# Three of four normalisations from VectorE to ScalarE, and the LayerNorm ahead of the attention product folded into its sum

## What was changed

The normalisations g, m and b become a ScalarE activation with scale rstd and bias -mean * rstd; GpSimd computes the bias (`shift`) behind each power. Normalisation a is left out as an instruction: x2 itself is transposed and multiplied with the attention, and x3 becomes product * rstd + x2c, where x2c = x2 - mean * rstd is made on GpSimd. The product with norm_w goes to GpSimd and is taken of y ahead of its scale; the scale yrms is applied in the sum x2. The semaphores of the B and C loads are split by even and odd batches. The table WHEN has a new order for all engines, of which the first lines are shown.

```diff
-        "g_rstd": ((0, 9, 30, 46),), "du": ((1, 18, 42, 75),),
+        "g_rstd": ((0, 1, 8, 40),), "du": ((2, 20, 43, 77),),
...
@@ -433,11 +438,18 @@
                 wait(pool, ready, b, k)
                 nc.gpsimd.tensor_tensor(dst, src, neg_half[:, 0:src.shape[-1]], ALU.pow).then_inc(done.sem, 1)
 
+            def shift(dst, mean, rstd):
+                return nc.gpsimd.tensor_scalar(dst, mean, rstd, -1.0, ALU.mult, ALU.mult)
+
             def slot(at):
 
                 if (b := at("g_rstd")) is not None:
                     wait(pool, zn_done, b - 1)
                     rsqrt(grstd[:, :], gve[:, :], g_ve, b, None, g_rstd)
+                    wait(pool, g_rstd, b)
+                    for h in range(H):
+                        i = shift(gshift[:, h:h + 1], gmv[:, h, 0:1], grstd[:, h:h + 1])
+                    i.then_inc(g_shift.sem, 1)
                 if (b := at("du")) is not None:
                     wait(pool, delta_done, b)
                     wait(pool, u_done, b)
...
@@ -469,11 +481,14 @@
                 if (j := at("m_rstd")) is not None:
                     wait(pool, xn1_done, j - 1)
                     rsqrt(mrstd[:, :], mve[:, :], m_ve, j, None, m_rstd)
+                    wait(pool, m_rstd, j)
+                    shift(mshift[:, :], mmv[:, 0:1], mrstd[:, :]).then_inc(m_shift.sem, 1)
                 if (j := at("xn1b")) is not None:
                     if j == 0:
                         pool.wait_ge(late_in, 16)
                     wait(pool, xn1_done, j)
                     wait(pool, ynw_done, j - 2)
+                    wait(pool, yss_done, j - 2)
                     nc.gpsimd.tensor_tensor(xn1b[:, j % 2], xn1[:, :], cst["proj_b"], ALU.add).then_inc(xn1b_done.sem, 1)
                 if (j := at("gden")) is not None:
 
@@ -499,16 +514,26 @@
                     wait(pool, combT_mm, j - 1)
                     nc.gpsimd.tensor_tensor(wdiag[:, :, :], ident.unsqueeze(1).to_broadcast([P, E, P]),
                                             whalf[:, j % 2, :].unsqueeze(2).to_broadcast([P, E, P]), ALU.mult).then_inc(wdiag_done.sem, 1)
+                if (j := at("ynw")) is not None:
+                    wait(pool, yv_done, j)
+                    wait(pool, x2_done, j - 1)
+                    nc.gpsimd.tensor_tensor(ynw[:, :], xn1b[:, j % 2], cst["norm_w"], ALU.mult).then_inc(ynw_done.sem, 1)
                 if (j := at("yrms")) is not None:
-                    wait(pool, ynw_done, j - 1)
+                    wait(pool, x2_done, j - 1)
                     rsqrt(yrms[:, :], yve[:, :], yve_done, j, None, yrms_done)
                 if (j := at("a_rstd")) is not None:
-                    wait(pool, xn2_done, j - 1)
+                    wait(pool, x3_done, j - 1)
                     rsqrt(arstd[:, :], ave[:, :], a_ve, j, None, a_rstd)
+                    wait(pool, a_rstd, j)
+                    shift(ashift[:, :], amv[:, 0:1], arstd[:, :]).then_inc(a_shift.sem, 1)
+                    wait(pool, a_shift, j)
+                    nc.gpsimd.tensor_scalar(x2c[:, :], x2[:, :], 1.0, ashift[:, :], ALU.mult, ALU.add).then_inc(x2c_done.sem, 1)
 
                 if (j := at("b_rstd")) is not None:
                     wait(pool, xn3_done, j - 1)
                     rsqrt(brstd[:, :], bve[:, :], b_ve, j, None, b_rstd)
+                    wait(pool, b_rstd, j)
+                    shift(bshift[:, :], bmv[:, 0:1], brstd[:, :]).then_inc(b_shift.sem, 1)
 
             pool.wait_ge(zeroed, 1)
             run("pool", slot)
@@ -607,6 +632,23 @@
                     fn(eth[:, c], hE[(c + 1) % 2][:, :], ACT.Tanh, scale=0.5).then_inc(eth_done.sem, 1)
 
 
+                if (b := at("zn")) is not None:
+                    if b == 0:
+                        act.wait_ge(x_in, 16)
+                    wait(act, g_shift, b)
+                    wait(act, zT_done, b - 1)
+                    for h in range(H):
+                        i = fn(zn[:, h], xin[:, b, h], ACT.Identity, scale=grstd[:, h:h + 1], bias=gshift[:, h:h + 1])
+                    i.then_inc(zn_done.sem, 1)
+                if (j := at("xn1")) is not None:
+                    wait(act, m_shift, j)
+                    wait(act, xn1b_done, j - 1)
+                    wait(act, xn1T_mm, j - 1)
+                    fn(xn1[:, :], x1[:, j // H % 2, j % H], ACT.Identity, scale=mrstd[:, :], bias=mshift[:, :]).then_inc(xn1_done.sem, 1)
+                if (j := at("xn3")) is not None:
+                    wait(act, b_shift, j)
+                    wait(act, xn3T_mm, j - 1)
+                    fn(xn3[:, :], x3[:, j % 2], ACT.Identity, scale=brstd[:, :], bias=bshift[:, :]).then_inc(xn3_done.sem, 1)
                 if (j := at("xh")) is not None:
                     wait(act, xn1T_mm, j)
                     wait(act, expert_mm, j - 1)
@@ -704,10 +746,6 @@
                 wait(dve, s_mv, j)
                 v.tensor_scalar(ve[:, :], mv[:, 1:2], 1e-5, None, ALU.add).then_inc(s_ve.sem, 1)
 
-            def normalize_unit(dst, src, mv, rstd, s_rstd, j, done):
-                wait(dve, s_rstd, j)
-                v.tensor_scalar(dst, src, mv[:, 0:1], rstd[:, :], ALU.subtract, ALU.mult).then_inc(done.sem, 1)
-
             def weighted_silu(j, c):
                 wait(dve, eth_done, j, c + 1)
                 v.scalar_tensor_tensor(eg[:, c], eth[:, c], 1.0, hE[(c + 1) % 2][:, :], ALU.add, ALU.mult).then_inc(eg_done.sem, 1)
@@ -724,26 +762,18 @@
                 wait(dve, s_mv, b, k)
                 v.tensor_scalar(ve, mv[:, :, 1], eps, None, ALU.add).then_inc(s_ve.sem, 1)
 
-            def normalize(dst, src, mv, rstd, s_rstd, b, k, done):
-                wait(dve, s_rstd, b, k)
-                for h in range(H):
-                    i = v.tensor_scalar(dst[:, h], src[:, h], mv[:, h, 0:1], rstd[:, h:h + 1], ALU.subtract, ALU.mult)
-                i.then_inc(done.sem, 1)
-
             def slot(at):
 
                 if (b := at("g_stats")) is not None:
                     if b == 0:
                         dve.wait_ge(x_in, 16)
+                    wait(dve, g_shift, b - 1)
                     stats(xin[:, b], gst, gmv, gve[:, :], 1e-5, g_stats, g_mv, g_ve, b, None)
                 if (b := at("u")) is not None:
                     wait(dve, uhalf_done, b)
                     wait(dve, du_done, b - 1)
                     wait(dve, skip_mm, b - 1)
                     v.scalar_tensor_tensor(u[:, :, :], uth[:, :, :], 1.0, uhalf[:, :, :], ALU.add, ALU.mult).then_inc(u_done.sem, 1)
-                if (b := at("zn")) is not None:
-                    wait(dve, zT_done, b - 1)
-                    normalize(zn, xin[:, b], gmv, grstd, g_rstd, b, None, zn_done)
                 if (b := at("delta")) is not None:
                     wait(dve, sp_pos_done, b)
                     wait(dve, sp_log_done, b)
...
@@ -806,13 +836,10 @@
                     wait(dve, x1_done, j // H)
                     v.bn_stats(mst[:, :], x1_of(j)).then_inc(m_stats.sem, 1)
                 if (j := at("m_mv")) is not None:
+                    wait(dve, m_shift, j - 1)
                     aggregate(mmv, mst, m_stats, m_mv, j)
                 if (j := at("m_ve")) is not None:
                     add_eps(mve, mmv, m_mv, m_ve, j)
-                if (j := at("xn1")) is not None:
-                    wait(dve, xn1b_done, j - 1)
-                    wait(dve, xn1T_mm, j - 1)
-                    normalize_unit(xn1[:, :], x1_of(j), mmv, mrstd, m_rstd, j, xn1_done)
                 if (j := at("xl")) is not None:
                     wait(dve, xh_done, j)
                     v.tensor_tensor(xl[:, :, :], halves(hE[0][:, 0:D]), xh[:, :, :].bitcast(F32), ALU.subtract).then_inc(xl_done.sem, 1)
@@ -843,38 +870,33 @@
                     wait(dve, yss_done, j)
                     wait(dve, yrms_done, j - 1)
                     v.tensor_scalar(yve[:, :], yss[:, :], 1.0 / D, 1e-6, ALU.mult, ALU.add).then_inc(yve_done.sem, 1)
-                if (j := at("ynw")) is not None:
-                    wait(dve, yrms_done, j)
-                    v.scalar_tensor_tensor(ynw[:, :], xn1b[:, j % 2], yrms[:, :], cst["norm_w"], ALU.mult, ALU.mult).then_inc(ynw_done.sem, 1)
                 if (j := at("x2")) is not None:
                     wait(dve, ynw_done, j)
-                    wait(dve, x3_done, j - 1)
-                    v.tensor_tensor(x2[:, :], ynw[:, :], x1_of(j), ALU.add).then_inc(x2_done.sem, 1)
+                    wait(dve, yrms_done, j)
+                    wait(dve, x2c_done, j - 1)
+                    wait(dve, xn2T_mm, j - 1)
+                    v.scalar_tensor_tensor(x2[:, :], ynw[:, :], yrms[:, :], x1_of(j), ALU.mult, ALU.add).then_inc(x2_done.sem, 1)
                 if (j := at("a_stats")) is not None:
                     wait(dve, x2_done, j)
                     v.bn_stats(ast[:, :], x2[:, :]).then_inc(a_stats.sem, 1)
                 if (j := at("a_mv")) is not None:
+                    wait(dve, a_shift, j - 1)
```

(92 more changed lines are left out.)

## The program it belongs to

```python
def _layernorm(x, axis=-1, eps=1e-05):
    m = jnp.mean(x, axis=axis, keepdims=True)
    v = jnp.var(x, axis=axis, keepdims=True)
    return (x - m) / jnp.sqrt(v + eps)
# block 0: selective scan over 256 steps, 256 channels, 16 states; its gate z is layernorm(x)
x = x + ssm(ctx_1024, _layernorm(x))
# block 1: 8 experts, the top 2 weighted; n = _layernorm(x)
y = n + (combined @ proj_w + proj_b)
x = x + norm_w * (y / jnp.sqrt(jnp.mean(y * y) + 1e-6))
# block 2: attention = softmax(query @ key.T) from ctx_1024; each of its rows sums to 1
x = x + einsum('bln,bmn->blm', _layernorm(x), attention)
# block 3: low-rank experts, alpha = softmax(relu(n @ W1 + b1) @ W2 + b2)
x = x + sum_k alpha_k * (U_k @ (V_k @ _layernorm(x)))
```

## Where the time went without the edit

| | before |
|---|---|
| time, median of 3 runs (lowest to highest) | 283.02 us (281.72 to 285.43) |
| the profiled execution, its span | 280.89 us, 279.1 us |
| busy: TensorE, VectorE, GpSimd, ScalarE | 238.9, 223.0, 152.5, 149.4 us |
| 0 to 60 us: TensorE, VectorE busy; granted clock | 37.16, 43.10 us; 0.77 |
| 225 to 279 us: TensorE, VectorE busy | 48.93, 25.40 us |
| zn on VectorE (L730, 128x256) | 8 of 719 ns |
| xn1, xn2, xn3 on VectorE (L709, 128x256) | 24 of 399 to 438 ns |
| ynw on VectorE (L848, 128x256) | 8 of 474 ns |
| x2, x3 on VectorE (L852, L867, 128x256) | 16 of about 418 ns |
| a power on GpSimd (L434, 128x1) | about 560 ns |
| xn1b on GpSimd (L477, 128x256) | 640 ns |
| dBu on GpSimd (L458, 128x512) | 64 of 1323 ns |
| scan on VectorE (L783, 128x512) | 64 of 1219 ns |
| ScalarE copy with bias, 128x256 (L534) | 476 ns |

### Profiler output for the unedited kernel

How to read it: one execution, slowest core, us unless ns; L and a number is a source line. 1 busy time by engine, 2 the same in 40 slices (tenths; PEclk the granted TensorE clock), 3 DMA queues, 4 the chain that set the end, 5 groups by cost and what they waited for, 6 DMA issues and landing times.

```text
span 279.1 us, 4324 instructions
## 1 busy us (share of the span) xinstructions
PE 238.9 (86%) x1324; PEld 193.7 (69%) x1324; DVE 223.0 (80%) x472; ACT 149.4 (54%) x414; POOL 152.5 (55%) x183
## 2 busy tenths in 40 slices
PE   7574846639789889699899999999999999999894
PEld 5453534428567868478779787996988889797752
DVE  2198898699999989999999999998987555743622
ACT  2256568664677885438578857475345142232230
POOL 3015567475769676838687669467862182340100
PEclk9965885776999999979999999999999999999999
DMA  7839239303198000029500050000000000000001
GB/s 263 369 124 382 94 119 354 137 0 113 39 255 353 2 4 0 0 67 312 230 0 2 1 152 19 20 0 4 0 19 4 1 0 21 0 0 21 19 0 39
DMA packets 7526, 24.70 MB, mean 89 GB/s; under 512 B 1224, under 2 KB 2896, under 8 KB 7120
## 3 DMA queue, kind: packets, MB, share of 16 engines
q1 hardware_dynamic: 7504, 24.44, 24.8%
HBM read 23.24 MB, written 1.18 MB: 88 GB/s over the span
## 4 chain that ended last, share of the span: by engine, by line
PE 33%; DVE 13%; issue 4%; ACT 2%; POOL 0%; POOLq 0%; DVEq 0%; ACTq 0%
PE hE L908 10%; PE pB L908 6%; DVE dA L783 5%; PE pA L908 5%; PE pP L908 5%; PE dA L908 4%; PE yT L989 2%; DVE hC L796 2%; DVE ew_raw L713 1%; PE pB L996 1%; DVE ew_raw L890 1%; PE dA L996 1%; PE pA L996 1%; DVE gap L828 0%; ACT L559 0%
## 5 line engine op out<-in xcount | busy, mean ns | idle before, releaser
L458 POOL TENSOR_TENSOR dBu<-du,Brep 128x512 f32<-128x512 f32 x64 | 84.2, 1323 | 31.2 <-DVE dA L783 29.3
L783 DVE TENSOR_TENSOR_SCAN dA<-dA,dBu 128x512 f32<-128x512 f32 x64 | 77.4, 1219 | 2.8 <-ACT dA L599 2.6
L599 ACT ACTIVATE dA<-delta,negA_n 128x256 f32<-128x256 f32 (+1 forms) x128 | 55.1, 463 | 0.0
L989 PE MATMUL yT<-early_sb,hC 128*128 128x128 f32 x256 | 41.7, 301 | 5.5 <-DVE hC L796 5.2
L796 DVE TENSOR_TENSOR hC<-dA,Crep 128x512 f32<-128x512 f32 x64 | 42.8, 680 | 1.8 <-PE yT L989 1.4
L989 PEld LDWEIGHTS yT<-early_sb,hC 128*128 128x128 f32 x256 | 33.4, 155 | 13.5 <-DVE hC L796 9.9
L597 ACT ACTIVATE dA<-zero 128x1 f32<-128x1 f32 x64 | 10.9, 170 | 38.0 <-DVE hC L796 38.0
L908 PE MATMUL hE<-ew_hi,xh 128*128 128x512 f32 x64 | 27.4, 428 | 0.6 <-DVE logit L822 0.5
L607 ACT ACTIVATE ew_raw<-hE 128x512 f32<-128x512 f32 x32 | 19.0, 592 | 15.5 <-PE hE L908 15.5
L713 DVE SCALAR_TENSOR_TENSOR ew_raw<-ew_raw,hE 128x512 f32<-128x512 f32 x32 | 21.5, 677 | 5.7 <-ACT ew_raw L607 5.6
L908 PE MATMUL hE<-ew_lo,xh 128*128 128x512 f32 x64 | 25.3, 395 | 0.0
(11 more groups left out here) (179 smaller groups left out, 469.1 us busy)
## 6 DMA issues: line engine op xcount, KB each, us to landing
Brep<-BC_rows SPq DMA_DIRECT2D x16, 512.0 KB, 7.5
Crep<-BC_rows SPq DMA_DIRECT2D x16, 512.0 KB, 8.3
ew_raw<-experts SPq DMA_DIRECT2D x1, 2048.0 KB, 10.4
late_sb<-late SPq DMA_DIRECT2D x1, 1950.0 KB, 10.2
xin<-x SPq DMA_DIRECT2D x1, 1024.0 KB, 12.4
out<-xout SPq DMA_DIRECT2D x8, 128.0 KB, 1.9
early_sb<-early SPq DMA_DIRECT2D x1, 763.0 KB, 4.6
ctx<-ctxT SPq DMA_DIRECT2D x1, 512.0 KB, 6.8
```

The source lines that it names most:

```text
L458: nc.gpsimd.tensor_tensor(dBu[:, n % 2], du[:, b % 2], rows(Brep, b, n).unsqueeze(1).to_broadcast([P, H, L]), ALU.mult).then_inc(dBu_done. ...
L599: i = fn(halves(dA[n % 2][:, :])[:, h, h:], delta[:, b % 2, h, h:], ACT.Exp, scale=negA_n[:, h * DS + n:h * DS + n + 1])
L783: v.tensor_tensor_scan(out=dA[n % 2][:, :], data0=dA[n % 2][:, :], data1=dBu[:, n % 2].rearrange("p h l -> p (h l)"), initial=0.0, op0=ALU ...
L989: i = nc.tensor.matmul(halves(yT[:, :])[:, k, h * P:(h + 1) * P], hC[:, n % 2, h, k * P:(k + 1) * P], ident, is_transpose=True, start=Fals ...
```

## Timing with the edit

Run time went down by 3.8%.

The changed kernel took 272.6 us (median of 4 runs, 272.18 to 272.74) against 283.21 us before (281.72 to 285.43): ratio 0.9617, 95% interval 0.9552 to 0.9681. The profiled executions stand 8.3 us apart (280.89 and 272.58 us), as do their spans (279.1 and 270.8 us). The other 2.3 us of the difference of medians is due to the profiled execution of before, which was one of the quicker ones.

What follows compares the result with a forecast made beforehand. VectorE was taken as the limit from 60 to 150 us, TensorE afterwards. Gains of 5 to 6 us there, 0.5 to 1 us earlier and 0.5 to 1 us at the end gave 283.0 - 7 = 276.0 us, range 270 to 281.5.

Steps and rivals of the forecast that it cites:

- Where VectorE's time counts: VectorE limits from 60 to 150 us, TensorE afterwards; roughly 7 us of relief lies ahead of 150 us, later relief is hidden.
- The terms of the sum: Gains of 5 to 6 us between 60 and 150 us, 0.5 to 1 us ahead of 60 us, 0.5 to 1 us at the end.
- The end: Last unit: transposes need no longer wait for the statistics; limited by TensorE's earlier work and the shifted copy, gain 0.5 to 1 us.
- The fear about TensorE: Last unit: TensorE is busy with the unit before until shortly ahead of the statistics' end, limiting the gain to 0.5 to 1 us.
- new waits: Ahead of 150 us: part of the 7 us relief becomes waits, as two normalisations pass through GpSimd and ScalarE, leaving 5 to 6 us.
- The other side (286 us): Scan: new GpSimd and ScalarE pieces delay dBu and dA by 0.15 us per step, 64 steps, 10 us; kernel takes 286 us.
- Counts and rows: ScalarE takes 32 normalisations, some 14 us; GpSimd about 40 shifts; normalisations hold VectorE 5.1 + 4.0 us between 60 and 200 us.

Runs made afterwards that it cites:

- The fold: Kernel before, in its order, with only x2 transposed, shift and x2c on GpSimd, x3 a fused sum, the xn2 instruction gone: 280.2 us, ratio 0.9887.

## Looking back

### Why the prediction was right, and what it left out

The prediction was 276.0 us (270 to 281.5), faster; measured were 272.6 us against 283.21, ratio 0.9617.

The main cause: VectorE, which set the pace ahead of 150 us, is relieved of some 17 us of work, and the queues of all engines are put in an order in which this relief reaches TensorE. By 150 us of the trace TensorE has worked 122.6 us instead of 115.6 us, by 200 us 171.9 instead of 165.0. Neither half brought the gain by itself. With 40 idle instructions, whose results nobody uses, added to VectorE in the changed kernel (22.5 us in all, VectorE busy 224.6 us against 223.0 before) the time was back at 282.85 us (ratio to before 0.9996). With the new operations in the old order it was 283.15 us (ratio 0.9997). The old operations in the new order, with six pieces moved to where their data flow allows them, took 318.69 us.

- **Where VectorE's time counts: right in direction.** The prediction had VectorE as the limit up to 150 us and TensorE behind it, and counted only relief ahead of 150 us. In the changed kernel 19 idle instructions ahead of 150 us (12.5 us) cost 7.7 us (280.25 us); 21 behind it (9.8 us) cost 2.0 us (274.56 us). So a microsecond counted 0.6 ahead and 0.2 behind, not nearly all and nothing. The page Perfetto Trace Analysis of the Trainium skill, section Optimization Strategies, says as a rule: when TensorE idles for other engines, speed up the ones that hold it up. The two halves agree with it, 7.7 us against 2.0.
- **The terms of the sum.** Forecast were 5 to 6 us between 60 and 150 us and 0.5 to 1 us ahead of it; TensorE's lead is 6.0 us there and 1.0 us ahead. The end was mis-sized: 0.5 to 1 us forecast, 2.0 us measured from the last unit's y to its output (19.95 us before, 17.95 after). The prediction feared that TensorE would still be busy with the unit before and that x3 would wait for the shifted copy. x3 does wait 1.34 us for it and still comes 2.2 us sooner after y: 0.65 us since the norm_w product has left the chain ahead of x2, 1.5 us since the transposes start beside the statistics. The fear about TensorE was right for the old order: with the new operations in it the transposes came 2.6 us behind the statistics and the end took 20.3 us; the new order removes that. The spans differ by 8.3 us; the rest up to 10.6 us is that the profiled execution of before, at 280.89 us, lay 2.3 us under its median.
- **The step that was missing.** The sum took the relief of VectorE as a gain by itself and said nothing of the new order of the queues, the larger part of the diff by lines. With the new operations in the old order relief brought nothing: in the first 100 us VectorE was busy 79.4 us and TensorE 67.6, where the changed kernel has 84.2 and 74.4, and the scan waited 6.7 us for ScalarE's dA instead of 2.6. The prediction allowed 1 to 2 us for new waits; in the changed kernel the scan waits 1.7 us for dA, less than before, and without the new order the waits would have taken the whole forecast. That the sum came out near the measured time though the order was left out of it is in part luck.
- **The other side (286 us): in the changed kernel it did not happen.** It was that GpSimd and ScalarE would delay every scan step by 0.15 us, 10 us in all. In the changed kernel all scans together wait 2.9 us, as before (2.8). With the new operations in the old order they wait 7.2 us, 0.07 us more per scan step; how much of the lost gain that is was not separated.
- **Counts and rows.** ScalarE got 24 normalisations, not 32, and GpSimd 32 shifts, not about 40. The 24 took 596 to 599 ns instead of the assumed 440, so the total of 14 us came out right by two errors. The page ScalarE: Activation LUTs of the Trainium skill, section What ACT_TABLE_LOAD costs, gives 186 ns + 0.833 ns per column and 93 ns for each scale or bias that comes from memory; at 256 columns and two of them that is 585 ns as an estimate, and the trace agrees. The 4.0 us that zn held between 60 and 200 us in the trace of before were four instructions, of which one pair took 3.24 us and the other the usual 0.72 us; at the usual time all four are 1.5 us.
- **The fold** alone in the old order took 280.2 us (ratio 0.9887, 0.9794 to 0.998): 0.6 to 5.8 of the 10.6 us, so not the whole. From the last y to the last output it still took 19.6 us.

Three things stay open. The pieces put on ScalarE in the old order stood where VectorE had run them; other places in the old order may keep some of the gain, and were not tried. The new order changes the queues of all five engines, five entries of the load and store queue among them (between 30 and 60 us the DMA engines were busy 0.61 of the time instead of 0.37); which queue counts was not tried. And with the load put back ahead of 150 us TensorE also ran at a lower clock for a while; how much of the 7.7 us is that, and how much waiting, was not separated.

### What to carry to other kernels

Find the stretch in which the relieved engine sets the pace, and count the relief that falls there first: here a microsecond of VectorE was worth 0.6 us ahead of 150 us and 0.2 us behind. Where queues have a fixed order, work moved to another engine stands before that engine's own critical pieces, and a piece that could start sooner still waits for its turn, so moving work and ordering the queues are one change: here neither the relief in the old order nor the old operations in the new order brought a gain. A normalisation that only scales and shifts rows can be applied behind a linear product if the sums of the product's matrix rows are known (here each is 1). Its statistics then can run beside the product instead of ahead of it, if the product's turn in the queue comes early enough: with the fold alone it did not, and the end stayed at 19.6 us.

### What the runs showed of the hardware that was not expected

A ScalarE activation with both scale and bias from memory takes about 598 ns for 128x256 (24 of them). The one with the bias alone from memory took 476 ns (L534 of before, whose source lies in PSUM). On VectorE the same normalisation took about 400 ns in most cases.

Some instructions on VectorE took about a microsecond longer than usual. In the timeline of the kernel before, the pair of zn of batch 3 took 3.24 us where the pair of batch 2 took 0.72 us, and u behind it 1.75 us where the median is 0.69 us, beside products on GpSimd:

```profile
113.69 1.27 POOL L467 TENSOR_TENSOR x<-y,xin 128x512 f32<-128x512 f32 x1
113.78 3.24 DVE L730 TENSOR_SCALAR zn<-xin,gmv,grstd 128x256 f32<-128x256 f32 x2
...
114.92 1.96 POOL L500 TENSOR_TENSOR ew_raw<-early_sb,whalf 128x1024 f32<-128x1024 f32 x1
...
116.94 1.75 DVE L743 SCALAR_TENSOR_TENSOR u<-uth,uhalf 128x512 f32<-128x512 f32 x1
```

The pair ends 0.1 us after the second product. The 40 idle instructions show it as well (median 399 ns, mean 562, longest 1429). No run isolates the cause.

With idle instructions on VectorE ahead of 150 us TensorE's clock rose later. Ten-microsecond windows of the changed kernel:

```profile
60.00:70.00 10.00, 7.30 (x34) 5.79 (x34) 9.73 (x20) 6.74 (x21) 7.17 (x9) 0.70 0.00 0
70.00:80.00 10.00, 10.00 (x55) 7.86 (x55) 9.82 (x18) 7.90 (x25) 7.43 (x9) 1.00 0.02 6
```

And with the 19 idle instructions ahead of 150 us:

```profile
60.00:70.00 10.00, 7.95 (x30) 5.99 (x29) 9.73 (x18) 5.27 (x17) 7.05 (x8) 0.50 0.00 0
70.00:80.00 10.00, 9.63 (x54) 8.02 (x54) 9.93 (x20) 7.99 (x24) 7.23 (x8) 0.93 0.01 2
```

In the second the clock stays at the lower level (0.50, 1.2 GHz) throughout the first window and rises later. Ahead of it, between 50 and 60 us, TensorE was busy 6.70 us in the changed kernel and 6.44 us with the load, both at 0.67. The profiled execution with all 40 shows the same (0.50 between 60 and 70 us), the one with the 21 behind 150 us does not (0.71). One execution was profiled of each.
